# Causal attention with values in two column groups, maxima units placed by due time, shift rows sent from GpSimd's queue, constants loaded during the FFN

## The chip, the cores and the metric

The kernel runs on the 8 cores of one Trainium2 chip. The metric is the device time of the slowest core in microseconds (us), as the median of several runs. Each core has TensorE (PE; its weight loads are PEld), VectorE (DVE), ScalarE (ACT), GpSimd (POOL) and SyncE (SP), which issues DMAs. Every engine runs its own instructions in the order of the program and waits at semaphores for the others.

## The reference, cut to what matters

The program is a stack of layers over 2048 tokens of 128 features: linear attention, FFN, delta rule, FFN, then causal attention, experts, a bilinear attention and experts again. The change is in the second FFN and in the causal attention behind it:

```python
x_proj = x @ Wqkv + bqkv                      # x: layernorm of the stream, 2048 x 128
q, k, v = ...                                 # 16 heads of 8
att = einsum('bhtd,bhsd->bhts', q, k) * (1.0 / sqrt(8))
att = where(tril(ones((T, T))), att, -inf)
y = softmax(att) @ v
x = x + y @ Wproj + bproj
```

## The kernel before

Every core computes all of the layers up to the causal attention for all 2048 tokens; only the last experts work on a core's own 256 rows. A layer is a row of stages (`Stage`, L38), and an engine enters the next one when all have left the last one. Before the attention stand the layernorm `f2ln` and the main block of the second FFN (`ffn`, L491). `causal_attention` (L800) then has four stages.

**caln** is a layernorm (L78), in whose block SP also loads the layer's nine weights and tables (L92) and eight groups of constant rows (L831: zeros and ones in `qs` and `ks`). **cap** projects to q, k and v: PE makes a 128-token tile at a time (L891), DVE adds the bias to q and k (L943) and to v (L946), PE transposes, ACT flattens (L915). Each of q and k is split into three bf16 parts, high by ACT (L920), middle and low by DVE, and their rows are sent by DMA from `ca_parts` home into `ca_qs` and `ca_ks`, where 8 pairs of heads lie with 64 partitions for each head: q's from SP (L871), k's from GpSimd (L884). ACT waits for the constant rows ahead of the first high part. Here only the first 512 tokens are sent; the other 1536 go as 12 + 12 DMAs (`rows_home`, L851) at the start of the next stage.

**caq** (`heads_in_pairs`, L1037) is the attention. A block is a quad of four heads and a chunk of 512 query rows; 16 blocks stand in the order chunk 0 of quads 0 to 2, then chunk 1, chunk 2, chunk 3 of quads 0 to 3, and chunks 2, 1, 0 of quad 3. A block of chunk c has 4(c+1) cells, one for each tile of 128 keys, 160 in all; a cell is two pairs of heads, 320 pairs in all. The work is:

- a maxima unit, 320 in all: two score matmuls (L1096, masks L1102) into one of two PSUM buffers, `s1`, and one reduction on DVE (L1257);
- after a block's last unit a chain: DVE negates (L1263), GpSimd splits into three parts (L1227 to L1230), PE turns them (L1149, `turn`), ACT copies (L1191), and four DMAs of 3 KB put these **shift rows** into `qs` (L1078, on SP's queue, behind SP's 12 DMAs of q rows);
- a pair: two score matmuls (L1121), the first of a block behind its shift rows, into a ring of three buffers, `s2`, and two exponentials on ACT (L1184);
- a values pass for each cell (L1142), four heads, in fp32, that accumulates in `pv`;
- behind a block's last cell the numerators (ACT, L1199), a transpose (PE, L1156), its copy (ACT, L1205) and the division (GpSimd, L1236, L1237).

`Beats` (L967) sets the order of this on PE, and through it on the others. Before each pair it places all units that the pair's block still needs, and more as long as DVE is not ahead of ACT by its plan; the turn comes three units behind the block's last; a values pass of all 512 columns comes after every second pair, for the cell three pairs back (its diagonal cells are narrower). **cao** (`project`) is the output projection.

```python
                for j in range(T_.PAIRS_END):
                    if j < 2 * N:
                        for u in T_.before[j]:
                            maxima(u)
                            ...
                        weights(j)
                    if 3 <= j and j % 2 and j < 2 * N + 3:
                        values((j - 3) // 2)
```

Of the kernel before, what the change touches and what calls it, by code (L numbers as in the profile page):

```python
# [490 lines left out]
def ffn(nc, G, W, name, dequantise):  # L491
# [4 lines left out]
    with Stage(nc, name) as S:  # L496
# [12 lines left out]
        layernorm(nc, G, name + "ln", [], True, G["ffn_gain"][:, 0:1], G["ffn_shift"][:, 0:1], quantised if dequantise else None)  # L509
# [17 lines left out]
        with nc.Block() as block:  # L527
            @block.tensor
# [271 lines left out]
def causal_attention(nc, G, W):  # L800
# [10 lines left out]
    with Stage(nc, "ca") as S:  # L811
        wqkv = S.sb("wqkv", [P, 3 * P])
        bqkv, bproj = S.sb("bqkv", [P, 3 * P]), S.sb("bproj", [P, P])
        wproj = S.sb("wproj", [P, P])
        tables = S.sb("tables", [P, 5, P], BF16)
        tablesf = S.sb("tablesf", [P, 5, P])
        qs, ks = S.sb("qs", [P, PAIRS, T], BF16), S.sb("ks", [P, PAIRS, T], BF16)

        parts = S.sb("parts", [P, 2, 3, T], BF16)
        nc.gpsimd.memset(parts[:, 0, 0, :], 0.0).then_inc(S("blanks"), 1)  # L820
        nc.gpsimd.memset(parts[0:SHIFT * PAIRS, 1, 0, :], 1.0).then_inc(S("blanks"), 1)

        def constant_rows(sp):
            sp.wait_ge(S("blanks"), 2)
            for half in range(2):
                low = HALF * half
                for dst, rows, value in ((qs, slice(low, low + SHIFT), 0), (ks, slice(low, low + SHIFT), 1),
                                         (qs, slice(low + SHIFT + ROWS, low + HALF), 0),
                                         (ks, slice(low + SHIFT + ROWS, low + HALF), 0)):
                    n = rows.stop - rows.start  # L830
                    sp.dma_start(dst[rows, :, :], parts[0:n * PAIRS, value, 0, :]).then_inc(S("constant"), 16)  # L831

        layernorm(nc, G, "caln", [
            (wqkv[:, :], W["ca_wqkv"]), (bqkv[:, :], W["ca_bqkv"].to_broadcast([P, 3 * P])),
# [3 lines left out]
            (tablesf[0:HALF, 4, :], W["ident"][HALF:P]), (tablesf[HALF:P, 4, :], W["ident"][0:HALF])], False, ahead=constant_rows)  # L838
        vh = S.sb("vh", [P, NT, NH, VW])
        y = S.sb("y", [P, NT, P])  # L840

        def rows_home(engine, s, columns, signal):


# [1494 lines left out]
```

## Time and profile before

| | |
|---|---|
| median of 3 runs | 1622.46 us (1617.52 to 1625.54) |
| profiled execution | 1615.95 us, span of its slowest core 1614.1 us |
| spans of the 8 cores | 1601.1 to 1614.1 us |
| busy over the span | PE 78%, DVE 62%, ACT 38%, POOL 23% |
| causal attention's pairs and maxima (caq) | 575.69 to 1112.60 us |

The trace is that of core 0, the slowest. A time is the start in us from the span's begin; "busy" leaves out waiting. The granted clock is a share of TensorE's full 2.4 GHz: 0.50 over a stretch means that it ran at 1.2 GHz throughout. Idle time ahead of an instruction is put down to what released it last.

### The profile page before, as it was taken

What the parts mean: (1) busy time and instruction counts of PE and PEld (TensorE: products, weight loads), DVE (VectorE), ACT (ScalarE), POOL (GpSimd) and SP (SyncE); (2) the same over time, 40 slices, a digit from 0 to 9 for tenths busy, and PEclk for the clock granted to TensorE, in tenths of its full rate; (3) what the DMA queues carried; (4) which work ended last, traced back from release to release, by engine and by line L of the source; (5) the groups of instructions that cost most, each with busy time, mean ns of one, the idle gap of its engine ahead of it and who ended that gap; (6) DMA issues with size and microseconds to landing.
All of it is one profiled execution on the core that took longest, in us unless ns stands there. A gap on an engine that the chain in (4) does not pass through costs nothing. (4 is left out here: it accounts for less than half of the span.)

```text
span 1614.1 us, 28992 instructions; the slowest of 8 cores (1601.1 to 1614.1 us)
## 1 busy us (share of the span) xinstructions
PE 1260.1 (78%) x11694; PEld 686.4 (43%) x11694; DVE 1005.0 (62%) x1755; ACT 614.7 (38%) x1198; POOL 376.9 (23%) x351
## 2 busy tenths in 40 slices
PE   3776468999967544888878888887699599899984
PEld 1322257888855322222222222213467244355553
DVE  3998456677653463777777777701773675677743
ACT  2010331000023313565765666654475102455433
POOL 2656224221011121211100111102000363144450
PEclk9898589999958757897997999958699799999996
DMA  3000100000000572000000000000300110000001
GB/s 120 0 0 0 28 15 2 4 3 3 3 1 19 74 102 38 2 1 1 2 1 1 1 1 2 2 1 1 108 1 1 30 41 9 0 1 2 1 1 40
DMA packets 16229, 26.96 MB, mean 17 GB/s; under 512 B 5792, under 2 KB 10784, under 8 KB 15584
## 3 DMA queue, kind: packets, MB, share of 16 engines
q1 hardware_dynamic: 14560, 21.96, 5.8%
q0 software_dynamic: 1536, 3.15, 1.4%
q8 instruction: 93, 1.52, 0.4%
q14 instruction: 40, 0.33, 0.1%
HBM read 16.38 MB, written 0.13 MB: 10 GB/s over the span
## 5 line engine op out<-in xcount | busy, mean ns | idle before, releaser
L1257 DVE TENSOR_REDUCE caq_most<-caq_s 128x2 f32<-128x1024 f32 (+3 forms) x320 | 326.9, 1061 | 141.7 <-PE caq_s L1102 75.6
L1184 ACT ACTIVATE caq_pt<-caq_s 128x512 f32<-128x512 f32 (+3 forms) x640 | 300.7, 535 | 190.8 <-PE caq_s L1121 105.9
L1121 PE MATMUL caq_s<-ca_qs,ca_ks 64*128 64x512 bf16 (+3 forms) x640 | 169.7, 376 | 69.3 <-ACT caq_pt L1184 36.8
L1142 PE MATMUL caq_pv<-caq_pt,ca_vh 128*9 128x512 f32 (+3 forms) x1280 | 159.0, 571 | 7.6 <-ACT caq_os L1199 7.6
L1096 PE MATMUL caq_s<-ca_ks,ca_qs 64*128 64x512 bf16 (+3 forms) x640 | 123.7, 387 | 44.2 <-DVE caq_most L1257 35.3
L1121 PEld LDWEIGHTS caq_s<-ca_qs,ca_ks 64*128 64x128 bf16 x640 | 46.3, 96 | 173.4 <-ACT caq_pt L1184 134.8
L2105 POOL TENSOR_TENSOR ahead_room<-ahead_room 128x512 f32<-128x512 f32 x56 | 77.7, 1387 | 141.3 <-ACT ahead_room L2084 141.3
L1236 POOL TENSOR_TENSOR caq_rden<-caq_sums,caq_minus 128x16 f32<-128x16 f32 x16 | 46.5, 2907 | 262.5 <-ACT caq_sums L1205 262.5
L1096 PEld LDWEIGHTS caq_s<-ca_ks,ca_qs 64*128 64x128 bf16 x640 | 31.6, 96 | 169.9 <-DVE caq_most L1257 111.4
L2113 DVE TENSOR_REDUCE bas_most<-bas_s 128x2 f32<-128x1024 f32 x64 | 77.7, 1223 | 39.1 <-PE bas_s L1968 39.1
L2084 ACT ACTIVATE ahead_room<-bas_s 128x1024 f32<-128x1024 f32 x64 | 65.6, 1024 | 89.0 <-PE bas_s L1986 89.0
L1982 PE MATMUL bas_s<-ba_qT,ba_kT 64*128 64x256 f32 x512 | 68.8, 388 | 2.6 <-ACT ahead_room L2084 1.2
L2009 PE MATMUL bas_pv<-ahead_room,ba_v 128*64 128x256 f32 x512 | 69.0, 390 | 0.1
L456 POOL TENSOR_TENSOR la_sq<-la_st,la_phi 128x512 f32<-128x512 f32 x36 | 54.4, 1514 | 42.8 <-DVE la_st L386 41.7
L275 PE MATMUL la_acc<-la_sq,la_pick 128*128 128x512 f32 x72 | 43.6, 703 | 18.7 <-POOL la_sq L456 18.7
L1659 ACT ACTIVATE dr_out<-drr_outs 128x128 f32<-128x128 f32 x16 | 4.4, 278 | 136.3 <-PE drr_outs L1621 136.3
L1573 PE MATMUL drr_bank<-drr_AT,drr_ma 64*64 64x64 f32 x1280 | 54.4, 219 | 0.0
L1573 PE MATMUL drr_bank<-drr_A,drr_mt 64*64 64x64 f32 x1280 | 50.0, 221 | 2.1 <-POOL drr_AT L1551 1.8
L1982 PEld LDWEIGHTS bas_s<-ba_qT,ba_kT 64*128 64x128 f32 x512 | 45.6, 187 | 13.8 <-ACT ahead_room L2084 6.2
L1227 POOL CAST caq_nm<-caq_negm 128x16 bf16<-128x16 f32 x16 | 3.2, 198 | 201.6 <-issue 194.6
L1896 POOL TENSOR_TENSOR ba_kT<-bak_by_cos,bak_by_sin 128x512 f32<-128x512 f32 x32 | 40.5, 1269 | 40.6 <-DVE bak_by_sin L1876 40.6
L1573 PEld LDWEIGHTS drr_bank<-drr_AT,drr_ma 64*64 64x64 f32 x1280 | 48.6, 135 | 0.0
(411 smaller groups left out, 2495.6 us busy)
## 6 DMA issues: line engine op xcount, KB each, us to landing
bak_w<-in_ba_w SPq DMA_DIRECT2D x8, 320.0 KB
ca_qs<-ca_parts SPq DMA_DIRECT2D x12, 192.0 KB
ca_ks<-ca_parts POOLq DMA_DIRECT2D x12, 192.0 KB, 15.8
m_up<-in_moe_up SPq DMA_DIRECT2D x2, 640.0 KB
m_down<-in_moe_down SPq DMA_DIRECT2D x2, 640.0 KB
la_cos<-in_la_cos SPq DMA_DIRECT2D x1, 1024.0 KB, 8.6
la_sin<-in_la_sin SPq DMA_DIRECT2D x1, 1024.0 KB, 11.0
ca_qs<-caq_rows SPq DMA_DIRECT2D x64, 3.0 KB
```

The source lines that it names most:

```text
L456: pool.tensor_tensor(sq[:, n % SQS, :], st[c % 2][:, e, :], phi[c % 2][:, 0, :], ALU.mult).then_inc(S("sq"), 1)
L1096: mm = nc.tensor.matmul(bank[:, h, 0:width], qs[half(h), 2 * q + a, t * P:(t + 1) * P], ks[half(h), 2 * q + a, k * CH:k * CH + width], sta ...
L1121: mm = nc.tensor.matmul(s2[job % RING][:, lo:CH], ks[half(h), 2 * q + a, k * P:(k + 1) * P], qs[half(h), 2 * q + a, c * CH + lo:(c + 1) * ...
L1142: mm = nc.tensor.matmul(pv[h * VW:h * VW + USED, lo:CH], vh[:, k, HEADS * q + h, :], pt[n % SLOTS][:, h, lo:CH], start=k == 0, stop=n == T ...
L1184: nc.scalar.activation(pt[n % SLOTS][:, 2 * a + h, lo:CH], s2[job % RING][:, lo:CH], ACT.Exp, scale=scale).then_inc(S("emptied"), 1)
L1257: nc.vector.tensor_reduce(most[b % 2][:, 2 * a:2 * a + 2, i, k:k + 1], s1[u % UNITS][:, :, 0:T_.width(u)], AX.X, ALU.max).then_inc(S("max" ...
L1573: mm = nc.tensor.matmul(dst[rows(q), h, :], still[rows(q), h, :], moving[rows(q), h, :], start=True, stop=True)
L1982: nc.tensor.matmul(s2[:, h, k, :], kT[head(h), p, (KT * m + k) * P:(KT * m + k + 1) * P], qT[head(h), p, :], start=k == 0, stop=False)
L2009: mm = nc.tensor.matmul(pv[p % 2][head(h), 0:OWN], v[:, KT * m + k, p, head(h)], pt[n % SLOTS][:, h, k, :], start=m == 0 and k == 0, stop= ...
L2084: nc.scalar.activation(pt[n % SLOTS][:, :, :, :].rearrange("p h k q -> p (h k q)"), s2[:, :, :, :].rearrange("p h k q -> p (h k q)"), ACT.Exp,
L2105: pool.tensor_tensor(total, pt[(n - 1) % SLOTS][:, :, 0, :] if m == 1 else total, pt[n % SLOTS][:, :, 0, :], ALU.add).then_inc(S("acc"), 1)
L2113: nc.vector.tensor_reduce(most[p % 2][:, t, c, :], scores(j), AX.X, ALU.max).then_inc(S("most"), 1)
```

## The change

It has these parts.

1. The attention's buffers, weights, tables and constant rows are set up ahead of the second FFN (`causal_ahead`): SP loads the nine weights in `f2ln`'s block and sends the eight constant groups in the FFN's main block, and it waits there for all of them. caln has no loads.
2. In cap, v's bias moves from DVE to one add on GpSimd over all of v, behind ACT's 16 copies of v from PSUM. The rows of chunk 1 are also sent here, behind those of chunk 0, on the same queues, in chunks of 512 columns (64 KB a DMA); the stage ends when chunk 0 has landed. Chunks 2 and 3 of q and of k, 48 DMAs, are sent by SP alone at the start of caq, and a unit waits for its own chunk.
3. `Beats` is written anew. Each maxima unit has a due time, counted back from its block's first pair (`NOTICE` 7 pairs ahead of it, `STEP` 1.1); it may stand up to `EARLY` 3 pairs ahead of that, and only where by a model of the engines it doesn't hold PE up. A values pass of 512 columns becomes two of 256, which may stand in different places, from one pair back. Turns, numerators and finishes stand where the model has their operands ready.
4. The shift rows are issued on GpSimd's queue, in `split`, which waits for ACT's copy.

```diff
...
-        layernorm(nc, G, name + "ln", [], True, G["ffn_gain"][:, 0:1], G["ffn_shift"][:, 0:1], quantised if dequantise else None)
+        layernorm(nc, G, name + "ln", [], True, G["ffn_gain"][:, 0:1], G["ffn_shift"][:, 0:1], quantised if dequantise else loads)
...
+            if constants:
+                @block.sync
+                def _(sp):
+                    constants(sp)
             @block.tensor
...
+    def loads(sp):
+        sp.dma_start(A["wqkv"][:, :], W["ca_wqkv"]).then_inc(S("loaded"), 16)
+        sp.dma_start(A["bqkv"][:, :], W["ca_bqkv"].to_broadcast([P, 3 * P])).then_inc(S("loaded"), 16)
...
+    def constants(sp):
+        sp.wait_ge(S("blanks"), 2)
+        for low in (0, HALF):
+            for dst, rows, value in ((A["qs"], slice(low, low + SHIFT), 0), (A["ks"], slice(low, low + SHIFT), 1),
+                                     (A["qs"], slice(low + SHIFT + ROWS, low + HALF), 0),
+                                     (A["ks"], slice(low + SHIFT + ROWS, low + HALF), 0)):
+                n = rows.stop - rows.start
+                sp.dma_start(dst[rows, :, :], parts[0:n * PAIRS, value, 0, :]).then_inc(S("constant"), 16)
+        sp.wait_ge(S("loaded"), 9 * 16)
...
-        layernorm(nc, G, "caln", [
-            (wqkv[:, :], W["ca_wqkv"]), (bqkv[:, :], W["ca_bqkv"].to_broadcast([P, 3 * P])),
...
-            (tablesf[0:HALF, 4, :], W["ident"][HALF:P]), (tablesf[HALF:P, 4, :], W["ident"][0:HALF])], False, ahead=constant_rows)
...
+    layernorm(nc, G, "caln", [], False)
...
+    CHUNKS = [slice(CH * c, CH * (c + 1)) for c in range(NC)]
...
+    def rows_home(engine, s, columns, signal, waits=None):
+        dst = (qs, ks)[s]
+        for part in range(3):
+            if waits:
+                engine.wait_ge(*waits[part])
+            for n in range(6):
+                if ORDER[s][n] == part:
+                    for half in range(2):
+                        at = HALF * half + SHIFT + D * n
+                        engine.dma_start(dst[at:at + D, :, columns], parts[HALF * half:HALF * (half + 1), s, part, columns]).then_inc(signal, 16)
...
+            @block.sync
+            def _(sp):
+                rows_home(sp, 0, CHUNKS[0], S("rows_q0"), [(R("high0"), 1), (R("middle0"), 1), (R("low0"), 1)])
+                rows_home(sp, 0, CHUNKS[1], S("rows_q1"), [(R("high1"), 1), (R("middle1"), 1), (R("low1"), 1)])
+                sp.wait_ge(S("rows_q0"), 12 * 16)
+                sp.wait_ge(S("rows_k0"), 12 * 16)
...
+            @block.gpsimd
+            def _(pool):
+                pool.memset(vh[:, :, :, D:VW], 1.0).then_inc(R("ones"), 1)
+                pool.wait_ge(R("xv"), NT)
+                pool.tensor_tensor(xv[:, :, :, :], xv[:, :, :, :],
+                                   bqkv[:, 2 * P:3 * P].rearrange("p (j d) -> p j d", d=D).unsqueeze(2).to_broadcast([P, NH, NT, D]),
+                                   ALU.add).then_inc(R("xv_bias"), 1)
+                rows_home(pool, 1, CHUNKS[0], S("rows_k0"), [(R("high0"), 2), (R("middle0"), 2), (R("low0"), 2)])
+                rows_home(pool, 1, CHUNKS[1], S("rows_k1"), [(R("high1"), 2), (R("middle1"), 2), (R("low1"), 2)])
...
+                def high(s, c, columns):
+                    act.wait_ge(R("flat"), 4 * (s + 1))
+                    nc.scalar.activation(parts[:, s, 0, columns], flat[:, s, columns], ACT.Copy).then_inc(R(f"high{c}"), 1)
+                for i in range(NT):
+                    act.wait_ge(R("xqk"), i + 1)
+                    nc.scalar.activation(xv[:, :, i, :], proj[i % RING][:, 2 * P:3 * P].rearrange("p (j d) -> p j d", d=D),
+                                         ACT.Copy).then_inc(R("xv"), 1)
+                for s in range(2):
+                    for n in range(4 * s, 4 * s + 4):
+                        flattened(n)
+                    high(s, 0, CHUNKS[0])
+                for s in range(2):
+                    high(s, 1, CHUNKS[1])
...
-                        nc.vector.tensor_tensor(xv[:, :, i, :],
-                                                proj[i % RING][:, 2 * P:3 * P].rearrange("p (j d) -> p j d", d=D),
-                                                bqkv[:, 2 * P:3 * P].rearrange("p (j d) -> p j d", d=D), ALU.add).then_inc(R("xv"), 1)
...
-    SHORT, CHAIN = 2, 7.0
-    LAG = 3
...
+    LAG, TOLERANCE, CHAIN, SLOTS, RING, UNITS = 1, 0.3, 3.6, 4, 3, 2
+    PASS, SWITCH, SPLIT = 0.866, 0.1, True
+    NOTICE, STEP, EARLY = 7, 1.1, 3
...
+        self.parts = [(n, lo, hi) for n in range(N)
+                      for lo, hi in (((0, CH // 2), (CH // 2, CH)) if self.low(n) == 0 and self.SPLIT else ((self.low(n), CH),))]
...
+        self.due = [0.0] * U
+        at = 2.0 * N
+        for x in reversed(range(U)):
+            b = self.units[x][0]
+            if x == self.last_unit[b]:
+                at = min(at, 2 * self.first_cell[b] - self.NOTICE)
+            at -= (0.075 + 2 * self.width(x) / 960) / self.STEP
+            self.due[x] = at
+        self.units_before, self.units_between, self.units_after, self.values_after = [], [], [], []
+        self.turns_before, self.turns_after, self.finishes_after = [], [], []
...
+        def unit(forced):
...
+            if not forced and (j < self.due[u] - self.EARLY or start > max(pe, lane) + self.TOLERANCE + (self.SWITCH if alone else 0)):
+                return False
...
+            while v < len(self.parts) and 2 * self.parts[v][0] + 1 + self.LAG <= j:
...
-                rows_home(sp, 0, REST, S("rest"))
-                for b, (q, c) in enumerate(blocks):
-                    sp.wait_ge(S("rows3"), b + 1)
-                    for h in range(HEADS):
-                        at = HALF * (h % 2)
-                        sp.dma_start(qs[at:at + 3, 2 * q + h // 2, c * CH:(c + 1) * CH],
-                                     rows3[b % 2][3 * TC * h:3 * TC * (h + 1), :]).then_inc(S(f"shift{b % 4}"), 16)
+                for c in (2, 3):
+                    rows_home(sp, 0, CHUNKS[c], C(f"rows_q{c}"))
+                    rows_home(sp, 1, CHUNKS[c], C(f"rows_k{c}"))
...
+                    if u == first_of_chunk[c]:
+                        pe.wait_ge(C(f"rows_q{c}"), 12 * 16)
+                        pe.wait_ge(C(f"rows_k{c}"), 12 * 16)
...
-                def values(n):
+                def values(v):
+                    n, lo, hi = T_.parts[v]
...
+                        mm = nc.tensor.matmul(pv[h * VW:h * VW + USED, lo:hi], vh[:, k, HEADS * q + h, :], pt[n % SLOTS][:, h, lo:hi],
+                                              start=k == 0 and lo == 0, stop=v == T_.last_part[T_.last_cell[b]])
                     mm.then_inc(S("values"), 1)
                 def turn(b):
...
+                    pool.wait_ge(S("rows3"), b + 1)
+                    for h in range(HEADS):
+                        at = HALF * (h % 2)
+                        pool.dma_start(qs[at:at + 3, 2 * q + h // 2, c * CH:(c + 1) * CH],
+                                       rows3[b % 2][3 * TC * h:3 * TC * (h + 1), :]).then_inc(S(f"shift{b % 4}"), 16)
...
-        ffn(nc, G, W, "f2", False)
-        causal_attention(nc, G, W)
+        with Stage(nc, "ca") as C:
+            A, loads, constants = causal_ahead(nc, C, W)
+            ffn(nc, G, W, "f2", False, loads, constants)
...
```

On PE, in block (quad 0, chunk 3), with `caq_s1` the maxima's buffers, `caq_s2` the pairs' and `caq_pv` the values'; the steady order before was:

```order
L1142 MATMUL caq_pv<-caq_pt2,ca_vh 9x512 x4
L1096 MATMUL caq_s11<-ca_ks,ca_qs 128x512 x2
L1121 MATMUL caq_s22<-ca_qs,ca_ks 128x512
L1121 MATMUL caq_s20<-ca_qs,ca_ks 128x512
L1096 MATMUL caq_s10<-ca_ks,ca_qs 128x512 x2
L1121 MATMUL caq_s21<-ca_qs,ca_ks 128x512
L1121 MATMUL caq_s22<-ca_qs,ca_ks 128x512
L1142 MATMUL caq_pv<-caq_pt3,ca_vh 9x512 x4
```

and it now is:

```order
L1264 MATMUL caq_pv<-caq_pt1,ca_vh 9x256 x4
L1216 MATMUL caq_s11<-ca_ks,ca_qs 128x512 x2
L1241 MATMUL caq_s20<-ca_qs,ca_ks 128x512
L1241 MATMUL caq_s21<-ca_qs,ca_ks 128x512
L1264 MATMUL caq_pv<-caq_pt2,ca_vh 9x256 x4
L1216 MATMUL caq_s10<-ca_ks,ca_qs 128x512 x2
L1241 MATMUL caq_s22<-ca_qs,ca_ks 128x512
L1241 MATMUL caq_s20<-ca_qs,ca_ks 128x512
L1264 MATMUL caq_pv<-caq_pt2,ca_vh 9x256 x4
```

One pass of 512 columns behind two pairs has become one of 256 columns behind each pair, with one maxima unit between a pass and the next pair as before. All 112 wide passes are parted in this way.

On PE, where the blocks grow to four chunks (before the first pair of block (quad 0, chunk 3)), `caq_nm31` being the block's shift values, the turn (48x128) stood like this, in a run of 12 units, the block's first pair 12 rows behind it:

```order
L1096 MATMUL caq_s10<-ca_ks,ca_qs 128x512 x2
L1096 MATMUL caq_s11<-ca_ks,ca_qs 128x512 x2
L1096 MATMUL caq_s10<-ca_ks,ca_qs 128x512 x2
L1149 MATMUL caq_s22<-identb,caq_nm31 48x128
L1096 MATMUL caq_s11<-ca_ks,ca_qs 128x512 x2
L1096 MATMUL caq_s10<-ca_ks,ca_qs 128x512 x2
L1096 MATMUL caq_s11<-ca_ks,ca_qs 128x512 x2
L1096 MATMUL caq_s10<-ca_ks,ca_qs 128x128 x2
L1102 MATMUL caq_s10<-ca_tables,identb 128x128 x2
```

and now like this:

```order
L1264 MATMUL caq_pv<-caq_pt2,ca_vh 9x256 x4
L1271 MATMUL caq_s20<-identb,caq_nm31 48x128
L1216 MATMUL caq_s11<-ca_ks,ca_qs 128x512 x2
L1241 MATMUL caq_s21<-ca_qs,ca_ks 128x512
L1241 MATMUL caq_s22<-ca_qs,ca_ks 128x512
L1249 MATMUL caq_s21<-ca_tables,identb 128x128
L1249 MATMUL caq_s22<-ca_tables,identb 128x128
L1249 MATMUL caq_s21<-ca_tables 128x128
L1249 MATMUL caq_s22<-ca_tables 128x128
L1264 MATMUL caq_pv<-caq_pt3,ca_vh 9x256 x4
```

The turn has moved among the pairs of the block before, with seven of them left between it and the block's first pair, and the run of units is gone: one unit stands with each pair. It is so for blocks 4 to 15; blocks 1, 2 and 3 have four, five and two pairs there. In the whole program 15 units now stand ahead of the first pair, where there were 22, and 250 of the 320 stand ahead of the end of block (quad 1, chunk 3), which is pair 208, and 70 beside the last 112 pairs.

On GpSimd, from the start of caq to the second block's split, `caq_rows` being the shift rows, before:

```order
L1241 MEMSET caq_minus 128x16
L851 DMA ca_ks<-ca_parts 8x8x1536 x12
L1227 CAST caq_nm30<-caq_negm0 128x4x4
L1228 TENSOR_TENSOR caq_remainder0<-caq_negm0,caq_nm30 128x16
L1229 CAST caq_nm30<-caq_remainder0 128x4x4
L1230 TENSOR_TENSOR caq_nm30<-caq_remainder0,caq_nm30 128x4x4
L1227 CAST caq_nm31<-caq_negm1 128x4x4
```

and now:

```order
L1383 MEMSET caq_minus 128x16
L1364 CAST caq_nm30<-caq_negm0 128x4x4
L1365 TENSOR_TENSOR caq_remainder0<-caq_negm0,caq_nm30 128x16
L1366 CAST caq_nm30<-caq_remainder0 128x4x4
L1367 TENSOR_TENSOR caq_nm30<-caq_remainder0,caq_nm30 128x4x4
L1371 DMA ca_qs<-caq_rows30 3x4x128 x4
L1364 CAST caq_nm31<-caq_negm1 128x4x4
```

The 12 large DMAs of k's rest are gone from here, and each block's four shift DMAs stand behind its four small operations. In cap 24 DMAs of 64 KB now stand on this queue behind the add of v's bias (L897), where 12 stood.

## Rows read from the trace of the kernel before

**Rows 1.** The page's costliest groups: line, engine, operation, count, busy us, mean ns.

```profile
L1257 DVE TENSOR_REDUCE caq_most<-caq_s 128x2 f32<-128x1024 f32 (+3 forms) x320 | 326.9, 1061 | 141.7 <-PE caq_s L1102 75.6
...
L2105 POOL TENSOR_TENSOR ahead_room<-ahead_room 128x512 f32<-128x512 f32 x56 | 77.7, 1387 | 141.3 <-ACT ahead_room L2084 141.3
```

**Rows 2.** Stretches: us; busy us of PE, PEld, DVE, ACT, POOL; clock; DMA share; GB/s.

```profile
575.69:595.20 19.51, 13.87 (x134) 6.55 (x134) 17.18 (x25) 1.82 (x3) 8.47 (x21) 0.50 0.95 116
595.20:625.00 29.80, 0.00 (x0) 0.00 (x0) 0.00 (x0) 0.00 (x0) 0.00 (x0) 0.50 0.51 85
625.00:1048.80 423.80, 351.92 (x3161) 106.61 (x3161) 312.48 (x312) 272.38 (x595) 53.69 (x78) 0.93 0.01 1
1048.80:1112.60 63.80, 53.96 (x357) 12.44 (x357) 0.04 (x1) 38.46 (x89) 6.84 (x8) 0.71 0.01 1
```

**Rows 3.** SP's queue, 510 to 700 us: start, us of issue, line, tiles, count.

```profile
530.20 0.85 SPq L831 DMA_DIRECT2D ca_ks<-ca_parts  x1
...
575.69 11.78 SPq L851 DMA_DIRECT2D ca_qs<-ca_parts  x12
587.52 94.08 SPq L1078 DMA_DIRECT2D ca_qs<-caq_rows  x20
```

**Rows 4.** Timeline of the FFN's end and the projection: start, us, [idle before <- releaser].

```profile
485.50 8.49 PE L534 MATMUL f_hid<-UT,w 128*128 128x512 f32 x16 [1.69 <-PEq L40]
...
515.25 0.69 DVE L576 SCALAR_TENSOR_TENSOR X<-f_z,f_xub 128x512 f32<-128x512 f32 x1 [1.56 <-PE f_z L543]
...
527.06 0.60 ACT L201 ACTIVATE UT<-caln_turned 128x512 f32<-128x512 f32 x1 [0.43 <-PE caln_turned L207]
...
555.77 0.63 ACT L920 ACTIVATE ca_parts<-cap_flat 128x512 bf16<-128x512 f32 x1 [5.70 <-DMA ca_ks<-ca_parts]
...
560.94 7.46 POOL L884 DMA_DIRECT2D ca_ks<-ca_parts  x12 [27.85 <-ACT ca_parts L920]
...
584.99 0.27 ACT L1191 ACTIVATE caq_rows<-caq_s 48x128 bf16<-48x128 f32 x1 [16.25 <-PE caq_s L1149]
```

**Rows 5.** DMA queues (q0 GpSimd's, q1 SP's), 575:626, then 606:623: packets, MB, share.

```profile
q0 software_dynamic: 960, 2.36, 35.3%
q1 hardware_dynamic: 984, 2.38, 30.6%
...
ca_ks<-ca_parts POOLq DMA_DIRECT2D x12, 192.0 KB, 15.8
...
q1 hardware_dynamic: 520, 1.21, 43.5%
q0 software_dynamic: 120, 0.20, 6.4%
```

**Rows 6.** ScalarE: the first exponentials, then the growth to four chunks and what follows.

```profile
625.89 1.09 ACT L1184 ACTIVATE caq_pt<-caq_s 128x512 f32<-128x512 f32 x2 [32.07 <-PE caq_s L1129]
...
848.58 0.27 ACT L1191 ACTIVATE caq_rows<-caq_s 48x128 bf16<-48x128 f32 x1 [5.34 <-PE caq_s L1149]
855.51 2.27 ACT L1184 ACTIVATE caq_pt<-caq_s 128x512 f32<-128x512 f32 x4 [6.66 <-PE caq_s L1121]
...
871.61 2.06 ACT L1184 ACTIVATE caq_pt<-caq_s 128x512 f32<-128x512 f32 x4 [0.58 <-PE caq_s L1121]
```

**Rows 7.** TensorE, two values passes and the matmul behind each.

```profile
885.96 1.04 PE L1142 MATMUL caq_pv<-caq_pt,ca_vh 128*9 128x512 f32 x8
886.94 0.39 PE L1096 MATMUL caq_s<-ca_ks,ca_qs 64*128 64x512 bf16 x2
...
898.87 0.62 PE L1142 MATMUL caq_pv<-caq_pt,ca_vh 128*9 128x256 f32 x8
899.42 0.45 PE L1096 MATMUL caq_s<-ca_ks,ca_qs 64*128 64x512 bf16 x4
```

**Rows 8.** Two stretches in which blocks grow by a chunk.

```profile
843.20:855.50 12.30, 6.83 (x47) 1.93 (x43) 11.29 (x13) 0.31 (x2) 0.84 (x4) 0.64 0.00 1
731.10:742.40 11.30, 6.36 (x43) 1.70 (x41) 10.28 (x12) 0.34 (x3) 0.84 (x4) 0.63 0.01 1
```

More of the change, by code:

```diff
@@ L488, in _, with ffn @@
                 to_stream(NC - 1)
-def ffn(nc, G, W, name, dequantise):
+def ffn(nc, G, W, name, dequantise, loads=None, constants=None):
     X, U, UT = G["X"], G["U"], G["UT"]
@@ L985, in __init__ @@
         self.last_unit = [max(u for u in range(U) if self.units[u][0] == b) for b in range(B)]
-        self.before, self.turns = [], []
-        dve = act = 0.0
-        u, ready = 0, {}
-        for j in range(2 * N):
-            b, k = self.cells[j // 2]
-            begun = u
-            while u <= self.last_unit[b] or (u < U and dve - self.SHORT * 1.2 <= max(act, ready[b])):
-                bu, i, ku, a = self.units[u]
-                dve += 0.075 + 2 * self.width(u) / 960
-                if u == self.last_unit[bu]:
-                    ready[bu] = dve + self.CHAIN
-                u += 1
-            act = max(act, ready[b]) + 2 * (0.07 + (CH - self.low(j // 2)) / 1200)
-            self.before.append(range(begun, u))
@@ new lines, in __init__, with spare @@
+        self.turns_before, self.turns_after, self.finishes_after = [], [], []
+        self.pair_job, self.turn_job, self.finish_job, self.numerators_before = [], {}, {}, {}
+        pe = lane = dve = 0.0
+        alone = False
+        unit_free, queue, negm = [0.0] * U, [], {}
+        u = v = 0
+        pending_turn, pending_finish = [], []
+        j = 0
+        def spare(until=None):
+            t = 0.0
+            for op in queue if until is None else queue[:until]:
+                t = max(t, op[0]) + op[1]
+                op[2] = t
+            return t
@@ new lines, in emptied, with job, room @@
+        def emptied(job):
+            spare()
+            return next(op[2] for op in queue if op[3] == job) + 0.15
+        def job(ready, busy):
+            jobs = sum(op[3] is not None for op in queue)
+            queue.append([ready, busy, 0.0, jobs])
+            return jobs
+        def room():
+            jobs = sum(op[3] is not None for op in queue)
+            return emptied(jobs - self.RING) if jobs >= self.RING else 0.0
+        def unit(forced):
+            nonlocal pe, lane, dve, alone, u
+            free = unit_free[u - self.UNITS] if u >= self.UNITS else 0.0
+            start = max(pe + (self.SWITCH if alone else 0), lane, free)
+            if not forced and (j < self.due[u] - self.EARLY or start > max(pe, lane) + self.TOLERANCE + (self.SWITCH if alone else 0)):
+                return False
+            b, i, k, a = self.units[u]
+            w = self.width(u)
+            masks = 0.11 if k == self.blocks[b][1] else 0.0
+            lane = start + w * 0.216 / CH + masks
+            pe, alone = start + masks, False
+            begun = max(dve, lane + 0.215)
+            dve = begun + 0.075 + 2 * w / 960
+            unit_free[u] = dve + 0.12
+            if u == self.last_unit[b]:
+                dve += 0.2
+                negm[b] = dve + 1.3
+                pending_turn.append(b)
+            u += 1
+            return True
```

430 lines of the change are left out of this document (230 added, 200 removed).

## The prediction

> **What bounds the kernel now.** I read the page first: VectorE spends 326.9 us on the 320 maxima units, 1.02 us each [rows 1]. Then the stretches of the attention [rows 2]. It runs from 575.69 to 1112.60 us, a third of the span, and no engine is full: between 625.00 and 1048.80 PE is busy 351.92 of 423.80 us, VectorE 312.48, ScalarE 272.38. So the time lies in how they wait for each other, and PE, which feeds both others in one order, is where they meet. Three kinds of loss are to be seen.
>
> The head: from 595.20 to 625.00 no compute engine does anything, at a DMA share of 0.51 [rows 2]. SP's queue says why: at 575.69 it issues the 12 DMAs of q's rest, and the shift rows stand behind them from 587.52 on [rows 3]. ScalarE had copied the first shift rows at 584.99 [rows 4], yet its first exponentials come only at 625.89, after 32.07 us of waiting [rows 6].
>
> The steps: where blocks grow by a chunk, ScalarE idles while PE and VectorE work through a run of units. At the growth to four chunks it idles 5.34 us, copies, and idles 6.66 more [rows 6]. VectorE is busy 11.29 of 12.30 and 10.28 of 11.30 us in two of these steps [rows 8]; there are three.
>
> The steady state: four exponentials take 2.06 us and then ScalarE waits 0.58 for scores [rows 6], so a cell costs 2.64 and a pair 1.32. On PE a values pass of 512 columns holds the next matmul for 886.94 - 885.96 = 0.98 us, one of 256 columns for 899.42 - 898.87 = 0.55 [rows 7]. Last, in the tail, where few units are left, VectorE has almost nothing (0.04 us of 63.80), ScalarE is busy 38.46 us and PE 53.96, at a granted clock of 0.71 against 0.93 in the stretch before [rows 2]: the same matmuls take longer there.
>
> **The change part by part**, against the profiled 1615.95 us; the median of the runs stands 1622.46 - 1615.95 = 6.5 above it, added at the end.
>
> *caln*: its block ends with SP's last issue, 530.20 + 0.85 = 531.05 [rows 3], though ScalarE is done at 527.66 [rows 4]. Without loads: -3.4.
>
> *FFN*: eight constant DMAs start when its main block does, 485.50 [rows 4]. By the last one's 0.85 us [rows 3] they need some 7 to 8 us of issue. Today the last is issued at 531.05 and all have landed at 555.77, when ScalarE's wait for them ends [rows 4]: 24.7 us later. So they land at about 518; the FFN ends at 515.94 [rows 4]. Bounds 0 and +2.4; the same bytes land under less other traffic there, so +1.
>
> *Projection*: the wait of 5.70 us for constants [rows 4] goes. GpSimd then issues k's rows of chunk 0 from 555.2 in 7.46 us and those of chunk 1 in as much again, to 570.2. Today the stage ends at 575.69, 7.3 us behind the last issue [rows 3, 4], and the second dozen lies inside that landing. I add 1.5 for rows that share the engines: -4.2 (bounds -5.7 and +1.8, where the second dozen hides under nothing). The bias of v costs four times 1.39 us by the nearest add of 512 columns [rows 1], 5.5 us, in GpSimd's idle 27.85 us [rows 4]; ScalarE's 16 copies stand beside PE's projection. Both at nothing; if v came late by all of it, +5.5. The attention starts at 575.7 - 3.4 + 1 - 4.2 = 569.1.
>
> *Head*: the first shift values are copied 9.3 us after the start (575.69 to 584.99), a little sooner with 15 units ahead instead of 22; I keep 9.3. From copy to exponentials on a free queue it takes 855.51 - 848.58 = 6.9 us [rows 6]. GpSimd's queue has never sent such rows here: the nearest row is its 192 KB row DMA at 15.8 us from issue to landing [rows 5], behind up to four issues of 7.46 / 12 = 0.62, some 18. The lower bound is 4.5, SP's 6.9 less its four issues. I take 6.9, since 3 KB in an idle queue is nearer to SP's row than 192 KB in a full one. First exponentials at 569.1 + 9.3 + 6.9 = 585.3, 40.6 us sooner.
>
> *First part*: to pair 208, 250 units stand in PE's order: 255 us of VectorE. Its share where it alone paces is 0.92 and 0.91 [rows 8] and 17.18 of 19.51 = 0.88 in the head [rows 2]; I take 0.90, 283.7 us, so to 852.8. The 208 pairs at 1.32 need 275 and fit in, which is close.
>
> *Second part*: 112 pairs with 70 units. A pair's floor is ScalarE's 2.06 / 2 = 1.03; today's steady price is 1.32. The parting itself costs PE something: 0.55 x 2 - 0.98 = 0.12 us for each of the 112 wide passes, 14 us in all; what it buys is that PE never turns from the scores for a whole 0.98 with ScalarE's ring of three running dry. I take the half, 1.18: 132.2 us, to 985.0. That presumes that the clock stays near the 0.93 of the busy stretch, because 70 units fill PE where the last stretch had none.
>
> The sum: 985.0 against 1112.6 is -127.6, so 1488.4 by this profile, **1495** by the median. Cross-check: 400 us for 320 pairs is 1.25 a pair; today it is 486.7 / 320 = 1.52.
>
> *Queues passed*: SP's queue loses the shift rows and gets 48 DMAs of 64 KB, which nobody waits for until chunk 2; divisions on GpSimd now stand behind a split that waits for ScalarE's copy, and late divisions hold nothing but `sums`.
>
> **The rivals.** (a) *Pairs no faster*: scores wait for ScalarE's ring as now, whatever the pass. Then only the head (40.6) and the three steps (12.3, 11.3, and an estimated 10, together 34) are gained and the parting's 14 is paid: 1615.95 - 40.6 - 34 + 14 + 6.5 = 1562. For it: PE is busy 0.83 of the first stretch already [rows 2], and an order has no slack to give. Against it: 0.58 idle for each cell stands right beside the 0.98 passes.
>
> (b) *VectorE full*: units come so evenly that it reaches 0.98 and pairs reach the floor: 569.1 + 260.2 + 115.4 = 944.7, so 1455. No stretch shows more than 0.92.
>
> (c) *The plan slips*: units fall behind their due times, the turn waits in PE's order and the steps come back, +34: 1529. The order alone can't exclude it; it would mean that the change doesn't do what it says.
>
> (d) *Rows wait for rows*: at the start of caq SP's 48 DMAs, 3.1 MB, are on the same engines as GpSimd's 3 KB rows. At 85 GB/s [rows 2] they take 37 us from 569.1, and if the shift rows finish only with the bulk, first exponentials come near 605, +20: 1515. The rows speak against it: by 606 us the software queue had 0.20 of its 2.36 MB left and the hardware queue 1.21 of 2.38 [rows 5], so the two advance side by side, neither behind the other. The Trainium skill (Trainium Kernel Development and Optimization, section Key Constraints) states that DMAs from all queues run on the same 16 DMA engines and interleave, and that issuing from several engines saves only issue time; by that rule alone the move of the shift rows would gain nothing but their place in the order.
>
> (e) *Slower: late shift rows.* If a shift row takes 18.3 us on GpSimd's queue as above, in every block, the seven pairs between turn and first pair cover 7 x 1.2 = 8.4 of it, and PE stands for 9.9 us in each of 13 blocks; blocks 1 to 3, with some four pairs, lose 14 each: 129 + 42 on top of 1495 is 1666. It decides from about 15.6 us on, where 13 x (15.6 - 8.4) + 3 x (15.6 - 4.4) eats the 127. For it: the only landing times of this queue in the trace. Against it: those are of large DMAs in a crowd, and rows of this size through SP take 6.9 with everything. The Trainium skill (SBUF — State Buffer, section "🔬 SBUF: two separate sides") warns of this queue: GpSimd writes the descriptors and is locked out while VectorE runs a two-port mode. Here VectorE runs reductions alone beside the shift rows, and the same page (section Who interferes with whom) states that these never contend.
>
> **How the numbers follow.** Forecast 1495: 0.58. (a) 1562: 0.16. (b) 1455: 0.08. (c) 1529: 0.06. (d) 1515: 0.05. (e) 1666: 0.07, of which 0.02 lands near the old time by a shift row of 15 to 16 us. The forecast's own bounds (share 0.88 to 0.92, pairs 1.08 to 1.28, projection, constants) are about 1475 to 1520. The range 1460 to 1565 takes in (a), (c) and (d) and leaves out (e) and most of (b), 0.15. A measurement of this kernel can tell 0.5%, 8 us. Faster 0.93, same 0.02, slower 0.05.
>
> **What would show it.** In the new profile: no stretch without a busy engine behind the projection, first exponentials near 585; from the shift DMAs (L1371) to the block's first scores about 7 us and no PE wait there; ScalarE's 0.58 for each cell shrunk; values passes of 0.55; VectorE near 0.90 until about 850 and no run of units without exponentials; a granted clock above 0.9 to the end. It is wrong if cells still take 2.6 us (a), if PE waits for shift rows (d, e), or if VectorE's share stays below 0.85 with PE waiting at turns (c).

## The result and the profile after

The changed kernel takes 1514.22 us (median of 4 runs, 1511.28 to 1516.27) beside 1621.85 of the kernel before in the same comparison: a ratio of 0.9336, 95% interval 0.9308 to 0.9364. The forecast was 1495 with a range of 1460 to 1565. In some executions of most of these kernels the cores of one die run at a lower granted clock and take some per cent longer; ratios and intervals leave these out, medians include them.

In the page after, the groups that answer to those of before [rows 1] are (line, engine, operation, tiles, count | busy us, mean ns | idle us before, releaser):

```profile
L1400 DVE TENSOR_REDUCE caq_most<-caq_s 128x2 f32<-128x1024 f32 (+3 forms) x320 | 320.5, 1060 | 72.2 <-PE caq_s L1216 41.5
L1310 ACT ACTIVATE caq_pt<-caq_s 128x512 f32<-128x512 f32 (+3 forms) x640 | 299.7, 535 | 81.5 <-PE caq_s L1249 55.4
L1264 PE MATMUL caq_pv<-caq_pt,ca_vh 128*9 128x256 f32 (+2 forms) x2176 | 171.2, 387 | 0.6 <-ACT caq_pt L1310 0.5
```

The line of the exponentials in the page before was:

```profile
L1184 ACT ACTIVATE caq_pt<-caq_s 128x512 f32<-128x512 f32 (+3 forms) x640 | 300.7, 535 | 190.8 <-PE caq_s L1121 105.9 <-PE caq_s L1129 82.8
```

The reductions and the exponentials cost what they did, but VectorE waits 72.2 us ahead of them instead of 141.7 [rows 1], and ScalarE 81.5 instead of 190.8. The values passes are now 2176 small matmuls and keep TensorE busy for 171.2 us, where 1280 of them took 159.0. VectorE's and ScalarE's work is the same, TensorE's a little more; the waits have shrunk.

Stretches of the slowest core, from the projection to the output projection (us; busy us of PE, PEld, DVE, ACT, POOL; granted clock; DMA share; GB/s):

```profile
533.30:587.52 54.22, 24.26 (x96) 15.80 (x96) 24.08 (x35) 21.52 (x38) 19.92 (x27) 0.69 0.37 58
587.52:605.09 17.57, 9.89 (x99) 5.01 (x101) 11.99 (x17) 1.55 (x2) 3.16 (x9) 0.50 0.51 88
605.09:714.00 108.91, 93.15 (x1152) 37.78 (x1148) 91.39 (x100) 66.99 (x161) 35.01 (x58) 0.93 0.11 17
714.00:948.70 234.70, 227.78 (x2671) 76.99 (x2671) 198.11 (x195) 200.28 (x421) 44.91 (x70) 1.00 0.01 2
948.70:1005.60 56.90, 54.10 (x629) 19.53 (x629) 21.98 (x26) 45.81 (x105) 16.17 (x22) 0.94 0.01 2
1005.60:1017.80 12.20, 1.06 (x12) 0.54 (x12) 0.00 (x0) 0.89 (x2) 3.31 (x2) 0.70 0.00 0
```

To be read against [rows 2]: the stretch with no busy engine is gone, and from block 6 on (714 us) PE is busy 227.78 of 234.70 us, 0.97, at the full clock. From 625.00 to 1048.80 of the kernel before it was 0.83, at a clock of 0.93. The two ends are worse: the projection takes 54.22 us, where it took 43.1 (532.6 to 575.69), and after the last exponentials 12.20 us pass before the output projection, where it was 8.

GpSimd's timeline shows where the projection's time lies:

```profile
557.20 14.81 POOL L875 DMA_DIRECT2D ca_ks<-ca_parts  x24 [4.71 <-ACT ca_parts L939]
587.52 0.11 POOL L1383 MEMSET caq_minus<- 128x16 f32 x1 [15.51 <-POOLq L40]
...
597.97 2.22 POOL L1371 DMA_DIRECT2D ca_qs<-caq_rows  x4 [1.41 <-ACTq L1319]
```

It has issued all its rows at 572.01 and then does nothing for 15.51 us; nothing else runs either (VectorE's last operation there ends at 568.7). In the steady state, TensorE and ScalarE of the same kernel look like this, to be held against [rows 7] and [rows 6]:

```profile
842.06 0.62 PE L1264 MATMUL caq_pv<-caq_pt,ca_vh 128*9 128x256 f32 x8
842.61 0.39 PE L1216 MATMUL caq_s<-ca_ks,ca_qs 64*128 64x512 bf16 x2
```

```profile
842.16 3.21 ACT L1310 ACTIVATE caq_pt<-caq_s 128x512 f32<-128x512 f32 x6 [0.24 <-PE caq_s L1241]
845.75 6.49 ACT L1310 ACTIVATE caq_pt<-caq_s 128x512 f32<-128x512 f32 x12 [0.38 <-PE caq_s L1241]
```

A pass holds PE 0.55 us, and ScalarE runs six or twelve exponentials without a wait, where it waited 0.58 after every four.

### The profile page after: what moved, and what is told of

It reads as the page before. It is cut to its first block and busy times, and to the rows that moved or that the text cites. A ratio compares the mean times of both kernels' runs of the same rounds, so it can differ in the third digit from the quotient of the medians.

```text
span 1512.8 us, 30851 instructions; the slowest of 8 cores (1502.7 to 1512.8 us)
## 1 busy us (share of the span) xinstructions
PE 1230.2 (81%) x12590; PEld 700.5 (46%) x12590; DVE 998.0 (66%) x1745; ACT 621.5 (41%) x1216; POOL 416.7 (28%) x416
## 5 line engine op out<-in xcount | busy, mean ns | idle before, releaser
L1400 DVE TENSOR_REDUCE caq_most<-caq_s 128x2 f32<-128x1024 f32 (+3 forms) x320 | 320.5, 1060 | 72.2 <-PE caq_s L1216 41.5
L1310 ACT ACTIVATE caq_pt<-caq_s 128x512 f32<-128x512 f32 (+3 forms) x640 | 299.7, 535 | 81.5 <-PE caq_s L1249 55.4
L1264 PE MATMUL caq_pv<-caq_pt,ca_vh 128*9 128x256 f32 (+2 forms) x2176 | 171.2, 387 | 0.6 <-ACT caq_pt L1310 0.5
L1241 PE MATMUL caq_s<-ca_qs,ca_ks 64*128 64x512 bf16 (+3 forms) x640 | 138.7, 355 | 18.3 <-ACT caq_pt L1310 8.8
L1264 PEld LDWEIGHTS caq_pv<-caq_pt,ca_vh 128*9 128x9 f32 x2176 | 32.4, 88 | 60.1 <-issue 30.5
## 6 DMA issues: line engine op xcount, KB each, us to landing
la_sin<-in_la_sin SPq DMA_DIRECT2D x1, 1024.0 KB, 11.2
```

The source lines that it names most:

```text
L1241: mm = nc.tensor.matmul(s2[job % RING][:, lo:CH], ks[half(h), 2 * q + a, k * P:(k + 1) * P], qs[half(h), 2 * q + a, c * CH + lo:(c + 1) * ...
L1264: mm = nc.tensor.matmul(pv[h * VW:h * VW + USED, lo:hi], vh[:, k, HEADS * q + h, :], pt[n % SLOTS][:, h, lo:hi], start=k == 0 and lo == 0, ...
L1310: nc.scalar.activation(pt[n % SLOTS][:, 2 * a + h, lo:CH], s2[job % RING][:, lo:CH], ACT.Exp, scale=scale).then_inc(S("emptied"), 1)
L1400: nc.vector.tensor_reduce(most[b % 2][:, 2 * a:2 * a + 2, i, k:k + 1], s1[u % UNITS][:, :, 0:T_.width(u)], AX.X, ALU.max).then_inc(S("max" ...
```

## The experiments

The kernels are compared by stages too. For each core of a profiled execution the trace gives the start of the layernorm `caln`, of caq, the first and last exponentials, the first of block 6, and the start of the output projection. The table has the median of the 8 cores for each stage in us (so the columns need not add up), and the ratio to the kernel before with its interval, where the comparison gave one.

| kernel | caln + cap | to first exponentials | blocks 0-5 | blocks 6-15 | to output projection | sum | ratio |
|---|---|---|---|---|---|---|---|
| before | 58.1 | 49.3 | 115.8 | 364.1 | 8.0 | 595.6 | |
| changed | 64.8 | 17.6 | 107.5 | 291.7 | 12.3 | 492.9 | 0.9336 [0.9308, 0.9364] |
| old_order | 63.5 | 19.2 | 115.1 | 366.5 | 12.3 | 577.7 | 0.9869 [0.9812, 0.9927] |
| passes_alone | 57.6 | 49.8 | 111.7 | 323.1 | 8.1 | 550.1 | 0.9669 [0.9604, 0.9733] |
| whole_passes | 63.0 | 17.7 | 113.4 | 315.2 | 12.2 | 521.6 | |
| scores_twice | 62.8 | 17.7 | 113.0 | 321.8 | 12.2 | 528.2 | |
| units_early | 62.2 | 17.6 | 108.8 | 310.6 | 12.2 | 512.3 | |
| shift_sp | 63.0 | 37.5 | 108.7 | 291.2 | 7.0 | 505.9 | 0.9439 [0.9326, 0.9552] |
| k1_caq | 52.2 | 16.9 | 107.5 | 291.2 | 12.1 | 480.6 | 0.9313 [0.9242, 0.9384] |
| chunk1_caq | 48.2 | 17.4 | 104.7 | 291.1 | 12.0 | 474.2 | 0.9308 [0.9225, 0.9392] |
| sp_between_5 | 49.5 | 15.0 | 102.5 | 290.6 | 7.7 | 465.1 | 0.9194 [0.9155, 0.9233] |
| sp_between_chain | 48.1 | 20.1 | 101.6 | 290.6 | 7.7 | 468.3 | 0.9216 [0.9157, 0.9276] |

**Head and order apart.** The changed kernel with the `Beats` and the loops of the kernel before:

```diff
...
-    LAG, TOLERANCE, CHAIN, SLOTS, RING, UNITS = 1, 0.3, 3.6, 4, 3, 2
...
+    SHORT, CHAIN = 2, 7.0
+    LAG = 3
...
-                    for v in T_.values_after[j]:
-                        values(v)
+                    if 3 <= j and j % 2 and j < 2 * N + 3:
+                        values((j - 3) // 2)
...
```

> The changed kernel's front and queues (constants in the FFN, rows by chunks, shift rows on GpSimd's queue) with the order of the kernel before: whole passes, units in runs ahead of the blocks that grow. Theory (head and order add up): first exponentials at the changed kernel's place, 17 to 18 us after the block's start, then pairs at 1.50 us and the three growth steps of 10 to 12 us back; from the layernorm's start to the output projection 604 - 24 = 580 us, total about 1595. Rival (shift rows on a queue of their own also close the gaps between blocks): under 560 us there.

The sum is 577.7 us: the front and the queues give 17.9 us of the 102.7, and the order and the passes the rest. In the blocks nothing is gained (366.5 us against 364.1), so the rival falls: a queue of their own for the shift rows closes no gap between blocks.

**The passes alone**, in the kernel before:

```diff
...
-                    if 3 <= j and j % 2 and j < 2 * N + 3:
-                        values((j - 3) // 2)
+                    if 3 <= j and j < 2 * N + 3:
+                        values((j - 3) // 2, (j - 3) % 2)
```

> The kernel before with the one edit that a values pass of 512 columns becomes two of 256, one behind each pair. Theory of the forecast (the wide pass is what leaves ScalarE waiting 0.58 us for each cell): a pair in blocks 10 to 12 falls from 1.33 us to about 1.20, total 25 to 35 us below the kernel before, 1590. Rival (parting costs TensorE 0.12 us for each of 112 passes and buys nothing without the new places of units): pairs at 1.33 to 1.40, total 1622 to 1640.

A stretch of this kernel from block 9 to block 12 (columns as above):

```profile
849.20:1011.30 162.10, 151.64 (x1734) 49.98 (x1735) 135.09 (x132) 130.42 (x268) 16.60 (x24) 0.96 0.01 2
```

ScalarE, in block 10, now runs sixteen exponentials without a wait:

```profile
899.00 8.72 ACT L1189 ACTIVATE caq_pt<-caq_s 128x512 f32<-128x512 f32 x16 [0.45 <-PE caq_s L1121]
```

Block 10 costs 1.18 us a pair, where it cost 1.32; blocks 6 to 15 fall from 364.1 to 323.1 us. Not all of these 41 us are ScalarE's waits: some 9 lie in blocks 13 to 15 (67.4 to 58.8 us), where the granted clock is also higher, 0.89 to 0.97 on the eight cores against 0.75 to 0.95. In blocks 6 to 12 the clock is what it was (0.93 to 0.96 before, 0.94 to 0.96 here), and 32 us are gained. The gaps between blocks and the three growth steps (12.3 us without exponentials at the last of them) stay. The gain is larger than was expected: 1566.50 us instead of 1590.

**The new order with whole passes:**

```diff
-    PASS, SWITCH, SPLIT = 0.866, 0.1, True
+    PASS, SWITCH, SPLIT = 0.866, 0.1, False
```

> Values passes of 512 columns again, placed by the same planner. Theory of the forecast (a wide pass leaves ScalarE's ring dry): a pair in blocks 6 to 13 costs 1.25 to 1.32 us instead of 1.17, +20 to +37, total 1534 to 1551. Rival (TensorE, busy 0.97 of those blocks, is the bound, and each parted pass costs it 0.12 us): pairs at 1.10 to 1.12, -13, total about 1501.

Blocks 6 to 10 of this kernel:

```profile
719.50:895.30 175.80, 161.40 (x1433) 46.31 (x1434) 149.20 (x146) 134.57 (x289) 32.16 (x50) 1.00 0.01 2
```

Blocks 9 to 12 cost 1.28 us a pair instead of 1.17, from the first exponentials of the first to the last of the last; blocks 6 to 15 cost 23.5 us more, and the profiled execution took 1544.28 us, as expected. PE does less work and is busy 0.92, at the same full clock: the wide pass costs waits, as the forecast had it, and the rival falls. With old_order's 366.5 us the new order is worth 51 us under whole passes; with passes_alone's 323.1 it is worth 31 under parted ones. Part of that is the clock, which in blocks 6 to 12 is 1.00 under the new order and was 0.93 to 0.96 under the old one.

**Is TensorE the bound now?**

```diff
                         room(job)
+                        if not diagonal:
+                            nc.tensor.matmul(s2[job % RING][:, lo:CH], ks[half(h), 2 * q + a, k * P:(k + 1) * P],
+                                             qs[half(h), 2 * q + a, c * CH + lo:(c + 1) * CH], start=True, stop=True)
```

> Each of the 192 pairs off the diagonal runs its two score matmuls twice into the same place, which gives TensorE 0.22 us more for such a pair and nobody else anything. Theory (TensorE, busy 0.97 of blocks 6 to 13, has become the bound): all of it shows, blocks 6 to 15 take 290 + 34 = 324 us and from the layernorm's start to the output projection it is some 40 us more than the 485 to 496 of the changed kernel. Rival (VectorE at 0.91 or ScalarE at 0.85 paces them, and TensorE only waits for these): blocks 6 to 15 stay under 300 us.

```profile
723.00:903.00 180.00, 178.06 (x2051) 60.52 (x2049) 152.45 (x146) 138.21 (x287) 32.07 (x50) 1.00 0.01 2
```

In this stretch, blocks 6 to 10, PE is busy 178.06 of 180.00 us. Blocks 6 to 15 take 30.1 us more; 168 of their pairs lie off the diagonal, 168 x 0.22 = 37 us of added work. So some four fifths of it shows, where all of it was expected: TensorE paces these blocks, with a small slack. The rival, that it only waits for the other two, falls.

**Due dates.**

```diff
-    NOTICE, STEP, EARLY = 7, 1.1, 3
+    NOTICE, STEP, EARLY = 7, 1.1, 1000
```

> Maxima units may stand as early as the planner finds room (271 instead of 249 ahead of the end of pair 208), the due dates have no say. Theory of the forecast (units beside the last pairs keep TensorE busy and its clock up): in the last blocks, 13 to 15, with no units left, the granted clock falls towards 0.7 and they cost 10 us more or over. Rival (TensorE's work is the same wherever it stands): 22 units of 0.22 us move 5 us from the last part to the first, blocks 6 to 15 stay within 4 us of 290.

Both expectations missed: the clock stayed up, and blocks 6 to 15 cost 18.9 us more. Its stretches of blocks 6 to 10 and 13 to 15:

```profile
715.90:888.40 172.50, 164.17 (x1920) 54.74 (x1920) 169.14 (x168) 137.16 (x289) 32.16 (x50) 1.00 0.01 2
...
975.30:1026.60 51.30, 47.78 (x515) 16.58 (x515) 0.00 (x0) 44.71 (x103) 9.71 (x6) 0.97 0.01 1
```

Units that stand early make VectorE the bound, 169.14 of 172.50 us, 0.98, at some 1.27 us a pair; at the end there are none, pairs cost 1.04 to 1.08, and the clock is still 0.97 (0.90 to 0.97 over the cores). The due dates spread VectorE's work over all pairs; they do not keep the clock up.

**The shift rows back on SP's queue:**

```diff
...
-                        pool.dma_start(qs[at:at + 3, 2 * q + h // 2, c * CH:(c + 1) * CH],
...
+                        sp.dma_start(qs[at:at + 3, 2 * q + h // 2, c * CH:(c + 1) * CH],
...
```

> The shift rows go back to SP's queue, behind its 48 row DMAs. Theory (the queue's order holds them): SP is free 48 x 0.656 = 31.5 us after the block's start, so the first exponentials come 38 us after it instead of 17.6, +20; GpSimd's closing wait at the block's end falls from 5.3 us to under 1.5, -4; later blocks unchanged; total about 1530. Rival (all queues share the DMA engines, so that a place in a queue does not matter): within 5 us of 1514.

SP's queue in this kernel, from the last row DMAs to the first shift rows:

```profile
624.90 7.83 SPq L875 DMA_DIRECT2D ca_ks<-ca_parts  x12
632.77 13.60 SPq L1204 DMA_DIRECT2D ca_qs<-caq_rows  x8
```

The stage starts at 600.70 there, so the shift rows leave 32 us later, and the first exponentials come 37.5 us after the start, 20 later than in the changed kernel. The end of the stage is 5.3 us shorter. By stages the kernel is 13 us longer, where some 16 were expected; in the timed runs the interval of its ratio overlaps that of the changed kernel.

**Rows of chunk 1.** First k's alone, then q's and k's, go to SP at the start of caq:

```diff
-                rows_home(pool, 1, CHUNKS[1], S("rows_k1"), [(R("high1"), 2), (R("middle1"), 2), (R("low1"), 2)])
...
+                rows_home(sp, 1, CHUNKS[1], C("rows_k1"))
```

> The k rows of chunk 1 are sent by SP at the start of the attention block instead of by GpSimd in the projection. Theory (the projection cannot end until GpSimd's own DMAs have landed, chunk 1's among them, 9 us behind chunk 0's): the projection shrinks from 54 us to about 45, GpSimd's closing wait ends within 1 us of the last k row of chunk 0, the first exponentials come 9 us sooner, total about 1505. Rival (the projection's end is set by how fast all rows together land): it stays at 52 to 54 us, total 1512 to 1516.

> Both q and k rows of chunk 1 are sent by SP at the start of the attention block. Theory (GpSimd's closing wait, and beside it the rows of chunk 1 slow those of chunk 0: 19.7 us from first issue to last landing against 13.1 in the kernel before): the projection takes 38 to 40 us, the attention starts 15 us sooner, total about 1499 to 1501. Rival (72 instead of 48 bulk DMAs beside the first shift rows give it back): copy to first exponentials grows from 8 to over 15 us and the total stays within 5 us of 1514.

The first takes 12.6 us off caln and cap, the second 16.6, and the head stays at 17 us with 72 row DMAs beside it in the second. The profiled executions took 1500.16 and 1497.93 us, near the 1505 and 1500 that were expected, but the medians of four are 1513.73 and 1513.74: in the timed runs neither is told from the changed kernel, as the intervals overlap. What ends the stage is GpSimd's closing drain, the instruction DRAIN that it runs at the end of each stage. From the traces (slowest core of each; this drain, the DMAs that GpSimd issued in that stage, and the last landing among them; the drain's record starts while the last rows are still being issued):

```
kernel          stage       drain start     end    us   DMAs   last landed
before          projection    565.96    574.62   8.66     12        574.08
changed         projection    567.71    585.95  18.24     24        584.93
k1_caq          projection    560.90    573.29  12.38     12        572.75
chunk1_caq      projection    563.00    571.35   8.35     12        570.81
before          attention    1118.52   1119.56   1.04     12        614.38
changed         attention    1011.49   1016.78   5.29     64        991.69
shift_sp        attention    1044.45   1044.52   0.07      0             -
```

In every projection the drain ends 0.5 to 1.0 us behind the last landing of GpSimd's own rows, though only chunk 0's are waited for: in the changed kernel those had landed at 576.89. From the first of these issues to the landing of chunk 0 it takes 13.1 us before, 19.7 in the changed kernel, 16.9 in k1_caq with q's chunk 1 still beside them, and 12.9 in chunk1_caq with none.

**Both ends mended.** All bulk rows and the shift rows on SP, by turns:

```diff
...
+                for b in range(len(blocks)):
+                    if b < 6:
+                        rows_home(sp, b % 2, CHUNKS[1 + b // 2], C(f"rows_{'qk'[b % 2]}{1 + b // 2}"))
+                    shift_rows(b)
...
```

> Rows of chunks 1 to 3 and the shift rows all on SP's queue, a dozen row DMAs between one block's shift rows and the next. Theory (GpSimd's closing wait grows with the DMAs that it issued, 5.3 us after 64 of them; a shift row waits for at most 12 row issues, 8 us, that it overlaps with the first chain of 9.4): projection as short as with chunk 1 moved, 37 us; first exponentials 16 to 18 us after the block's start; the closing wait 0 to 1 us; from the layernorm's start to the output projection 479 - 4 = 475 us. Rival (row DMAs in front hold the shift rows of blocks 1 to 3): blocks 0 to 5 take over 120 us instead of 112, and it is 480 us or more.

> The kernel with rows and shift rows by turns on SP's queue once more, for its time: 465 us from the layernorm's start to the output projection against some 492 of the changed kernel, so about 1514 - 27 = 1487 us, 0.917 of the kernel before. If the projection's end or the closing wait came back in other executions it would be over 1500.

The sum is 465.1 us in both profiled executions, 10 less than expected, as blocks 0 to 5 gained too. The first comparison gave no interval (median 1506.54 us), the second gives 1486.83 us and 0.9194, an interval wholly below that of the change. This version beats both kernels. One more edit, in `Beats` 8.0 in place of `CHAIN` for the first three blocks, puts 21 units ahead of the first pair:

> As the run before, and for the first three blocks the planner reckons 8.0 us instead of 3.6 from the turn's copy to the scores, so that 21 instead of 15 units stand ahead of the first pair. Theory (VectorE stands idle while the first shift rows travel, and blocks 3 to 5 are then paced by it): 4 to 6 us less than the run before. Rival (what is placed earlier only delays the first pairs): within 1.5 us of it.

The expected gain did not come: it is 3 us longer by the table, as the first exponentials come 5 us later and blocks 0 to 5 gain 1. In the timed runs the two are not told apart.

## Why the prediction was right, and where it missed

*Pairs*: from the first to the last exponentials 399.7 us were forecast; 107.5 + 291.7 = 399.2 came. The cause is the one given: passes_alone and whole_passes show that a pass of 512 columns is what leaves ScalarE dry. So rival (a) fell. Rival (c) fell too: ahead of blocks 6 and 9, where ScalarE stood for 11.2 and 12.3 us, the gap in the changed kernel is under 0.5.

That the two parts also came close, 269 us instead of 267.5 up to pair 208 and 130.0 instead of 132.2 behind it, is in part luck. The first part was priced by VectorE's share, 0.90; it was 0.87 (251.25 of 288.08 us, 587.52 to 875.60), and from block 6 on it is TensorE that paces (scores_twice), at 1.18 us a pair. TensorE's own work had no term in the sum, and its time happens to lie close to VectorE's (259.87 of the same 288.08 us). The prediction's check of this part was also wrong: 208 pairs at 1.32 need 275 us, but only 267.5 lie between its first exponentials (585.3) and 852.8, so they would not have fitted. Blocks 0 to 5 cost 1.49 us a pair; what bounds the first of them is not separated here. Rival (b) did not come, yet its ground was wrong: units_early shows VectorE at 0.98.

*Clock*: the second part assumed that it would stay near 0.93 because units fill TensorE up to the end. It stayed up, but units are not needed for it. The last blocks, 13 to 15, of old_order, passes_alone and whole_passes (slowest core of each, columns as above):

```profile
1022.00:1091.30 69.30, 56.67 (x442) 14.78 (x438) 6.69 (x10) 45.42 (x104) 15.72 (x22) 0.83 0.01 1
1011.80:1070.10 58.30, 50.32 (x561) 17.38 (x556) 6.67 (x10) 45.78 (x104) 10.38 (x13) 0.94 0.01 2
975.50:1036.20 60.70, 52.81 (x509) 16.98 (x509) 22.16 (x26) 45.70 (x105) 16.20 (x22) 0.97 0.01 2
```

Over the eight cores the clock there is 0.75 to 0.95 in the kernel before and 0.75 to 0.87 in old_order, which have the old order and whole passes; 0.89 to 0.97 with parted passes alone; 0.97 to 1.00 with the new order alone; 0.94 to 1.00 with both. So each of the two raises it without the other, and the reason given was only one of two.

*Projection*: the step that failed. Forecast was 59.0 - 3.4 - 4.2 = 51.4 us for caln and cap, and it is 64.8. The 3.4 came: caln fell from 14.8 to 11.4 us (medians of the cores). The 4.2 did not: cap went from 43.3 to 53.5, 10.2 us longer and far outside the stated bounds of -5.7 and +1.8. The working had chunk 1's rows lie inside the landing of chunk 0's, and took the stage to end when chunk 0 had landed. The runs show two prices: GpSimd's drain holds the stage until chunk 1's have landed (8.0 us after chunk 0's, 576.89 to 584.93), and chunk 0's land 19.7 us after the first issue, where it was 13.1, with twice the rows on the engines. Without both, in chunk1_caq, caln and cap take 48.2. The add of v's bias, which was put at nothing, did cost nothing: it ends at 552.50, and GpSimd then waits 4.71 us for ScalarE.

*Head*: 16.2 forecast, 17.6 measured; the copy comes 9.4 us after the start as taken, and the first rows land later in the crowd, 5.8 us at most. Of all 64, in the view of the shift DMAs' line:

```profile
DMA to landing us min/median/max: 1.6/1.7/5.8
```

That is far from the 15.8 on which rival (e) stood; it fell. The prediction called the 15.8 the only landing times of this queue, but the DMA view of the same trace also has it with the 64 KB rows of the projection, at a median of 5.2 us, from which (e) would have been much less likely. Rival (d) named a first exponential near 605 and 1515 us, and both came, but not by its mechanism: the shift rows were not held by the bulk (chunk1_caq, 72 DMAs beside them), the stage began 18 us late. Its rule, the Trainium skill's (Trainium Kernel Development and Optimization, section Key Constraints), is that another queue saves only issue time. The traces agree: in shift_sp the issue of the 48 row DMAs held SP from 600.70 to 632.77, while ScalarE had copied the shift rows at 610.42. And in sp_between_5, where SP alone sends rows and shift rows by turns, the first exponentials come 15.0 us after the start, sooner than with a queue of their own. The gain was the place in the order, not the queue.

*Closing*: taken as untouched, it grew from 8.0 to 12.3 us: GpSimd's drain again.

The sum of these misses, 13.4 + 1.4 - 0.5 + 4.3 = 18.6, lies near the 19 us between 1495 and 1514, but that is partly luck, as the forecast was built on one core and on the profiled execution. For that the forecast was 1488.4, and 1514.66 came, 26 us more: some 21 by the steps above on the slowest core, 4 because its `caln` starts at 521.92 where 517.7 was taken, and 1.5 behind the attention. The 6.5 us that were added for the median were not needed, as the median after lies beside its profiled execution. The FFN and the constants came out as taken, as far as this can be told: `caln` starts at 516.7 to 522.3 us on the cores before and at 517.4 to 521.9 after.

## What to carry to other kernels

Where three engines feed each other through one in-order engine, look at how long that engine is away on its longest instruction group: cutting it in two gained 41 us in blocks 6 to 15, 32 of them at an unchanged clock, although it adds 112 x 0.12 = 13 us of work. Count a DMA that is moved into an earlier stage not by its issue alone: ask what the stage's end waits for on that engine. Before a transfer gets a queue of its own, ask whether a better place in the queue that it has does as well. And spread the work of an engine that is nearly full by when it is due, not by when there is room.

## What the runs showed of the hardware

GpSimd's drain at the end of a stage waits for the landing of every DMA that GpSimd issued there, waited for or not: it ends 0.5 to 1.0 us behind the last of them in every projection of the table. Where all have long landed and GpSimd's last operation has ended it still takes time, which grows with their number and not with their size: 0.07 us after none, 1.04 after 12 of 192 KB, 5.29 after 64 of 3 KB, some 0.08 us each. In units_early the last of 64 had landed 74 us before, and it took 5.30.

A 3 KB DMA from GpSimd's queue landed in 1.7 us (median of 64), with VectorE's reductions running beside it for 0.84 of the time (198.11 of 234.70 us from block 6 on). The Trainium skill (SBUF — State Buffer, section Who interferes with whom) states that reductions never contend with GpSimd on this chip. The trace agrees; no run here put another VectorE operation beside these DMAs.
